# A selective scan's decay exponents from differences of cumulative sums, held in three 16-bit parts

## What was changed

The exponent from s to t becomes the difference of two cumulative sums, S[t] - S[s]. The sums are taken once, in `ssm_inputs`, with tokens along the columns (`turned_sums`), and cut into three 16-bit parts. They are stored to DRAM and read back in two layouts: `at_t`, 12 rows of -1 signs and 3 rows of sums of t, and `at_s`, 12 rows of sums of s and 3 rows of ones. One 16-bit product of these 15 rows gives all four heads of a tile; a second one of a scaled identity (256) and a mask (-128 where t < s) pushes the unwanted half far below zero. The product by GpSimd in the scan (`decays`) is gone, and a is held above -120.

```diff
+class Sums:
+    PARTS = 3
+    HEADS = PARTS * NH
+    ROWS = HEADS + PARTS
+    FIRST = 4
+    def __init__(self, nc, sb):
+        self.at_s, self.at_t = sb("sums_s", [self.ROWS, NT, P], F16), sb("sums_t", [self.ROWS, NT, NH * P], F16)
+        self.diag, self.early = sb("sums_diag", [P, P], F16), sb("sums_early", [P, P], F16)
+        self.dram = nc.dram_tensor("ssm_sums", [self.PARTS, NT * NH, P], F16).ap()
...
 # ssm_inputs, vector
-            nc.vector.scalar_tensor_tensor(out=a[:, :, :], in0=raw[:, :, :], scalar=-1.0,
-                                           in1=ea[:, :].unsqueeze(1).broadcast_to([P, NT, NH]),
-                                           op0=ALU.mult, op1=ALU.mult).then_inc(a_ready, 1)
+            chain(dve, dve_step, nc.vector.scalar_tensor_tensor(out=a[:, :, :], ...), 8)
+            nc.vector.tensor_scalar(a[:, :, :], a[:, :, :], -120.0, None, ALU.max).then_inc(a_ready, 1)
+            dve.wait_ge(part_step, 1)
+            chain(dve, part_step, nc.vector.tensor_tensor(rest[:, :], VB[:, 2 * P:3 * P], part[:, 0, :], ALU.subtract), 2)
+            chain(dve, part_step, nc.vector.tensor_scalar(part[:, 1, :], rest[:, :], 1.0, None, ALU.mult), 3)
+            nc.vector.tensor_tensor(part[:, 2, :], rest[:, :], part[:, 1, :], ALU.subtract).then_inc(part_step, 1)
 # ssm_inputs, sync
+            sp.wait_ge(signs, Sums.PARTS + 1)
+            sp.dma_start(sums.at_t[0:Sums.HEADS, :, :], sign[...] broadcast to NT tiles).then_inc(sums.ready, 16)
+            sp.wait_ge(part_step, 4)
+            sp.dma_start(sums.dram.rearrange("i r t -> r i t"), part[:, :, :]).then_inc(stored, 16)
+            sp.wait_ge(stored, 16)
+            sp.wait_ge(constants, 1)
+            for b in range(BATCH):
+                sp.dma_start(at_t[:, b, first, :], rows[:, b, first, :]).then_inc(sums.in_first, 16)
+            for i in range(Sums.PARTS):
+                sp.dma_start(sums.at_s[i * NH:(i + 1) * NH, :, :], cols[i]).then_inc(sums.in_first, 16)
+            for b in range(BATCH):
+                sp.dma_start(at_t[:, b, rest_of, :], rows[:, b, rest_of, :]).then_inc(sums.in_rest, 16)
 # ssm_inputs, gpsimd, ahead of its copies
+            nc.gpsimd.memset(sums.at_s[:, :, :], 1.0).then_inc(constants, 1)
+            chain(pool, signs, nc.gpsimd.memset(sign[:, :, :], 0.0), 1)
+            for i in range(Sums.PARTS):
+                chain(pool, signs, nc.gpsimd.affine_select(out=sign[:, :, :], ..., fill=-1.0, ...), i + 2)
+            nc.gpsimd.tensor_scalar(sums.diag[:, :], c.ident[:, :], 256.0, None, ALU.mult).then_inc(constants, 1)
+            nc.gpsimd.tensor_scalar(sums.early[:, :], c.upto[:, :], 128.0, -128.0, ALU.mult, ALU.add)\
+                .then_inc(constants, 1)
 # ssm_inputs, tensor
+            nc.tensor.matmul(VB[:, 2 * P:3 * P], av, c.upto[:, :], start=True, stop=True).then_inc(turned_sums, 1)
             nc.tensor.matmul(CU[:, 0:P], c.upto[:, :], av, start=True, stop=True)
 # ssm_inputs, scalar, between the logarithm and the exponentials of the sums
+            act.wait_ge(turned_sums, 1)
+            nc.scalar.copy(part[:, 0, :], VB[:, 2 * P:3 * P]).then_inc(part_step, 1)
 # ssm_scan, tensor
             def decay(r, q):
-                pe.wait_ge(am_ready, k + 1)
+                if isinstance(k, int) and k == 0:
+                    pe.wait_ge(sums.ready, 16)
+                    pe.wait_ge(sums.in_first, 16 * (BATCH + Sums.PARTS))
+                if isinstance(k, int) and k == Sums.FIRST - 1:
+                    pe.wait_ge(sums.in_rest, 16 * BATCH)
                 wait(pe, dd_ready, k)
                 for b in range(BATCH):
-                    last = nc.tensor.matmul(DB[b][:, :, :], c.after[:, :], am[:, b, :, :], start=True, stop=True)
+                    tile = bass.ds(b * TILES + k, 1)
+                    nc.tensor.matmul(DB[b][:, :, :].rearrange("p h t -> p (h t)"), sums.at_s[:, tile, :],
+                                     sums.at_t[:, tile, :], start=True, stop=False)
+                    last = nc.tensor.matmul(DB[b][:, :, :], sums.diag[:, :],
+                                            sums.early[:, :].unsqueeze(1).broadcast_to([P, NH, P]),
+                                            start=False, stop=True)
                 last.then_inc(decay_done, 1)
 # ssm_scan, gpsimd
-            def decays(r, q):
-                wait(pool, decay_done, k)
-                nc.gpsimd.tensor_tensor(am[:, :, :, :], upto, each, ALU.mult).then_inc(am_ready, 1)
-            periods(pool, ((weigh, 0), (fade, 0), (decays, 2), (masked, 1), (gate, 0), (low_weights, 0)), K)
+            periods(pool, ((weigh, 0), (fade, 0), (masked, 1), (gate, 0), (low_weights, 0)), K)
```

More of the change, by code:

```diff
@@ L1239, in moe, with ssm_inputs @@
         moe_combine(nc, c, f"{name}_comb", xT, eo, id16, store)
-def ssm_inputs(nc, c, name, xT, dt_half, a, ecum, etot):
+class Sums:
[7 more added lines that the diff above has]
+        self.dram = nc.dram_tensor("ssm_sums", [self.PARTS, NT * NH, P], F16).ap()
+        self.ready, self.in_first, self.in_rest = (nc.alloc_semaphore(f"ssm_sums_{what}")
+                                                   for what in ("ready", "in_first", "in_rest"))
+def ssm_inputs(nc, c, name, xT, dt_half, sums, ecum, etot):
     with ExitStack() as ctx:
@@ L1261, in ssm_inputs @@
         ea = sb("ea", [P, NH])
+        a = sb("a", [P, NT, NH])
+        part = ctx.enter_context(nc.sbuf_tensor(f"{name}_part", [P, Sums.PARTS, P], F16))
+        rest = sb("rest", [P, P])
+        sign = ctx.enter_context(nc.sbuf_tensor(f"{name}_sign", [Sums.HEADS, NH, P], F16))
+        turned_sums, part_step, stored, constants, signs = (
+            sem("turned_sums"), sem("part_step"), sem("stored"), sem("constants"), sem("signs"))
         ps = [ctx.enter_context(nc.psum_tensor(f"{name}_ps{i}", [P, G * P], F32)) for i in range(2)]
@@ L1321, in _ @@
             nc.vector.tensor_scalar(dt_half[:, :, :], raw[:, :, :], 0.5, None, ALU.mult)
-            nc.vector.scalar_tensor_tensor(out=a[:, :, :], in0=raw[:, :, :], scalar=-1.0,
-                                           in1=ea[:, :].unsqueeze(1).broadcast_to([P, NT, NH]),
-                                           op0=ALU.mult, op1=ALU.mult).then_inc(a_ready, 1)
+            chain(dve, dve_step, nc.vector.scalar_tensor_tensor(out=a[:, :, :], in0=raw[:, :, :], scalar=-1.0,
+                                                                in1=ea[:, :].unsqueeze(1).broadcast_to([P, NT, NH]),
+                                                                op0=ALU.mult, op1=ALU.mult), 8)
@@ new lines, in _ @@
+            nc.vector.tensor_scalar(a[:, :, :], a[:, :, :], -120.0, None, ALU.max).then_inc(a_ready, 1)
[3 more added lines that the diff above has]
+            nc.vector.tensor_tensor(part[:, 2, :], rest[:, :], part[:, 1, :], ALU.subtract).then_inc(part_step, 1)
+        @block.sync
@@ new lines, in _ @@
+        def _(sp):
+            sp.wait_ge(signs, Sums.PARTS + 1)
+            sp.dma_start(sums.at_t[0:Sums.HEADS, :, :],
+                         sign[:, :, :].rearrange("r h t -> r (h t)").unsqueeze(1)
+                         .broadcast_to([Sums.HEADS, NT, NH * P])).then_inc(sums.ready, 16)
+            sp.wait_ge(part_step, 4)
+            sp.dma_start(sums.dram.rearrange("i r t -> r i t"), part[:, :, :]).then_inc(stored, 16)
+            sp.wait_ge(stored, 16)
+            sp.wait_ge(constants, 1)
+            rows = sums.dram.rearrange("i (b k h) t -> i b k (h t)", b=BATCH, h=NH)
+            cols = sums.dram.rearrange("i (n h) t -> i h n t", h=NH)
+            at_t = sums.at_t[Sums.HEADS:Sums.ROWS, :, :].rearrange("i (b k) t -> i b k t", b=BATCH)
+            first, rest_of = slice(0, Sums.FIRST), slice(Sums.FIRST, TILES)
+            for b in range(BATCH):
[4 more added lines that the diff above has]
+                sp.dma_start(at_t[:, b, rest_of, :], rows[:, b, rest_of, :]).then_inc(sums.in_rest, 16)
@@ L1326, in _ @@
         @block.gpsimd
         def _(pool):
+            nc.gpsimd.memset(sums.at_s[:, :, :], 1.0).then_inc(constants, 1)
+            chain(pool, signs, nc.gpsimd.memset(sign[:, :, :], 0.0), 1)
+            for i in range(Sums.PARTS):
+                chain(pool, signs, nc.gpsimd.affine_select(
+                    out=sign[:, :, :], in_=sign[:, :, :], compare_op=ALU.not_equal, fill=-1.0, base=-NH * i,
+                    pattern=[[-1, NH], [0, P]], channel_multiplier=1), i + 2)
+            nc.gpsimd.tensor_scalar(sums.diag[:, :], c.ident[:, :], 256.0, None, ALU.mult).then_inc(constants, 1)
@@ L1329, in _ @@
+            nc.gpsimd.tensor_scalar(sums.early[:, :], c.upto[:, :], 128.0, -128.0, ALU.mult, ALU.add)\
+                .then_inc(constants, 1)
+            pool.wait_ge(constants, 3)
             pool.wait_ge(seh_ready, 2)
@@ L1368, in _ @@
             av = a[:, :, :].rearrange("p t h -> p (t h)")
+            pe.wait_ge(seh_ready, 2)
```

(20 more changed lines are left out.)

## The computation

```python
# B, L = 2, 2048; model width 128, state 128, 4 heads of 64
proj = einsum('bld,pd->blp', rmsnorm(x), in_proj_w)      # z, x_ssm, B, C, dt_raw
x_conv = silu(conv_4_taps(x_ssm))
dt = softplus(dt_raw + dt_bias)
dA = exp(-exp(A_log) * dt)                               # one number per token and head
def step(h, inp):                                        # over the tokens
    h = h * dA_t + dtx_t[..., None] * B_t
    y_t = einsum('bhpn,bhn->bhp', h, C_t)
y = (y + D * xh) * silu(z)
return residual + einsum('bli,di->bld', y, out_proj_w)
```

## Baseline

| what | value |
|---|---|
| timed, median of 3 | 923.45 us |
| the profiled execution, its span | 923.06 us, 921.3 us |
| scan | about 57.6 to 230 us of the span |
| busy from 80 to 220 us (140 us) | TensorE 133.7, weight loads 108.2, VectorE 103.5, ScalarE 95.1, GpSimd 122.0 us |
| granted TensorE clock from 80 to 220 us | 1.00 |
| VectorE per tile: residual L1725, taps L1739 (6), z gate L1749, x gate L1757, add L1773, causal mask L1764 | 0.42, 2.71, 0.68, 0.69, 0.68, 0.41 us, in this order and without a gap over 0.1 us |
| then GpSimd: masked product L1648, gate L1673 | 2.36, 1.27 us |
| then TensorE: output product L1552 (8 matmuls) | 1.16 us |
| starts of the masked product L1648 in two successive tiles | 139.16 and 149.58 us |
| TensorE, decay of one tile: its first matmul, and the first matmul after the decay | 143.81 and 145.53 us |
| issue of a load of 128 KB by SyncE, and issue to landing | 0.33 to 0.47 us; 2.0 us |

### Profiler output for the unedited kernel

The page is one execution under the profiler, slowest core; times in us unless marked ns, Lnnn a source line. Parts: engine busy times, 40 slices in busy tenths (PEclk is TensorE's granted clock), DMA queues, the critical chain, the costliest instruction groups (busy, mean ns, idle before and its releaser), DMA issues. The chain is left out here.

```text
span 921.3 us, 18032 instructions
## 1 busy us (share of the span) xinstructions
PE 831.6 (90%) x5835; PEld 536.1 (58%) x5835; DVE 650.9 (71%) x1573; ACT 601.0 (65%) x1324; POOL 444.5 (48%) x371
## 2 busy tenths in 40 slices
PE   2659999998789999989999899998789999989998
PEld 1537777777434444756666466665344444846665
DVE  5746777766666665668886499999766665667774
ACT  2757666675357667868888545553357767868887
POOL 2128888887663212322222498988662222412222
PEclk9769999999799999989999799999899999989999
DMA  5010111111000000000000000000000000000001
GB/s 151 1 34 18 45 43 34 34 34 36 0 1 1 1 1 1 2 1 2 2 1 2 0 2 0 0 0 0 1 1 1 1 1 1 2 2 23 25 19 30
DMA packets 18558, 12.76 MB, mean 14 GB/s; under 512 B 3204, under 2 KB 17976, under 8 KB 18488
## 3 DMA queue, kind: packets, MB, share of 16 engines
q1 hardware_dynamic: 15784, 9.23, 3.5%
q0 software_dynamic: 544, 2.10, 0.7%
q10 hardware_dynamic: 2160, 0.53, 0.3%
HBM read 9.76 MB, written 2.10 MB: 13 GB/s over the span
## 5 line engine op out<-in xcount | busy, mean ns | idle before, releaser
L1210 POOL TENSOR_TENSOR moe_comb_el<-moe_comb_e,moe_comb_eh 128x512 f16<-128x512 f32 x42 | 48.6, 1157 | 167.7 <-ACT moe_comb_e L1192 167.7
L952 POOL TENSOR_TENSOR moe_disp_el<-moe_disp_e,moe_disp_eh 128x512 f16<-128x512 f32 x42 | 48.5, 1155 | 154.6 <-ACT moe_disp_e L903 154.6
L816 DVE TENSOR_REDUCE moe_disp_mx<-moe_disp_M 128x1 f32<-128x512 f32 x128 | 82.9, 685 | 35.3 <-PE moe_disp_M L686 35.3
L1188 ACT ACTIVATE moe_comb_eh<-moe_comb_L,sc 128x512 f16<-128x512 f32 x128 | 87.9, 687 | 29.2 <-PE moe_comb_L L1083 28.0
L900 ACT ACTIVATE moe_disp_eh<-moe_disp_L 128x512 f16<-128x512 f32 x128 | 76.3, 596 | 33.6 <-PE moe_disp_L L676 33.6
L1131 DVE TENSOR_REDUCE moe_comb_mx<-moe_comb_M 128x1 f32<-128x512 f32 x112 | 76.1, 685 | 22.9 <-PE moe_comb_M L1058 22.7
L1096 PE MATMUL moe_comb_O<-moe_eo,moe_comb_eh 128*128 128x129 f16 x512 | 85.4, 221 | 0.0
L1098 PE MATMUL moe_comb_O<-moe_eo,moe_comb_eh 128*128 128x128 f16 x512 | 85.3, 219 | 0.0
L1924 PE MATMUL att_CUM<-att_kv,upto 128*128 128x360 f32 (+1 forms) x192 | 79.2, 508 | 0.8 <-POOL att_kv L2006 0.3
L834 DVE TENSOR_TENSOR moe_disp_el<-moe_disp_L,moe_disp_eh 128x512 f16<-128x512 f32 x86 | 58.3, 683 | 30.7 <-ACT moe_disp_L L906 30.7
L2006 POOL TENSOR_TENSOR att_kv<-att_qk,att_vx 128x1152 f32<-128x1152 f32 x32 | 69.5, 2172 | 20.6 <-DVE att_qk L2033 18.3
(11 more groups left out here) (343 smaller groups left out, 2473.8 us busy)
## 6 DMA issues: line engine op xcount, KB each, us to landing
x_res<-in_x_dram POOLq DMA_DIRECT2D x2, 1024.0 KB, 11.9
ssm_ew<-in_Wg SPq DMA_DIRECT2D x16, 128.0 KB, 2.0
ssm_ew<-in_Wu SPq DMA_DIRECT2D x16, 128.0 KB, 2.2
ssm_ew<-in_Wd SPq DMA_DIRECT2D x16, 128.0 KB, 2.3
out<-x_res SPq DMA_DIRECT2D x16, 128.0 KB, 1.8
se_nat<-in_slot_embeds ACTq DMA_DIRECT2D x1, 512.0 KB, 5.2
wp_nat<-in_in_proj_w SPq DMA_DIRECT2D x1, 384.0 KB
wout_nat<-in_out_proj_w SPq DMA_DIRECT2D x1, 128.0 KB
```

The source lines that it names most:

```text
L816: last = nc.vector.tensor_reduce(mx[:, j, c4:c4 + 1], MB[i % 2][:, :], AX.X, ALU.max).then_inc(maxed, 1)
L1188: nc.scalar.activation(eh[:, n % RING, :], LB[n % BANKS][:, :], ACT.Exp, bias=c.sc[:, k:k + 1])\
```

## Timing with the edit

New time over old: 1.0092, so slower.

The changed kernel takes 931.64 us (median of 4 runs, 930.14 to 932.86) against 924.04 us for the kernel before; the ratio is 1.0092, with a 95% interval of 1.0076 to 1.0107, which is 7.0 to 9.9 us; the two medians differ by 7.6 us. The kernel before was timed again beside the experiments, and their ratios are to these runs: 924.12 us for the first three (median of 21 runs, of which one took 4657 us and is left out of the ratios) and 922.75 us for the last two (7 runs). The profiled execution took 931.80 us, with a span of 930.0 us against 921.3 us.

What follows compares the result with a forecast made beforehand. It took a ring over VectorE, GpSimd and TensorE to bound the scan at 10.4 us a period, with TensorE just under it. Nothing gained in the scan and 5.6 us added at the border gave 929 us, range 926 to 932.5.

Steps and rivals of the forecast that it cites:

- this gap: Between the two blocks, last VectorE product to the scan's first matmul, 3.0 us before: forecast 5.6 us longer.
- Its parts: Border: limit 0.2, product 0.6, copy 0.3, three VectorE steps 1.0, store issue 0.4, landing 2.0, seven issues 2.8: 7.3 us.
- a cheaper decay: Scan: GpSimd's 1.9 us product goes and TensorE's decay halves, both off the ring; no gain worth counting.
- a ring: Scan: waits linking VectorE, GpSimd's masked product and gate, and TensorE's output product set the period, 10.4 us.
- The strongest way to the other side: Scan: TensorE's own order limits each period; 16 times 0.86 us saved, less 5.6, 915 us; chance of faster 0.09.
- the start of the scan: Scan's first tiles: no term of their own; the scan was to keep its period.
- the constants are made while GpSimd was idle: First block: making the constants on idle GpSimd was given no cost.
- The four 16-bit passes of a tile: Scan, TensorE: four half-precision passes of 512 columns keep half of the decay's 1.7 us, 0.85 us.

Runs made afterwards that it cites:

- the first three: Changed kernel with seven loads moved into the scan's block, 927.38 us; with constants one block earlier, 928.55; kernel before with scan's half alone, 924.52.
- the last two: GpSimd's masked product done for one sequence of the two: on the changed kernel 917.46 us, on the kernel before 910.28 us.

## Review

### Why the kernel became slower, and what the prediction had right and wrong

**The main cause: the added work stands at a border where every engine waits.** The cumulative sums are taken, cut into three 16-bit parts, stored to DRAM and loaded again at the end of the first block, and the scan's block starts only when SyncE has issued the last of seven loads. From the product that makes a to the scan's first matmul it is 8.01 us instead of 2.99: 5.02 us more. With only the seven loads moved into the scan's block this gap fell by 3.60 us, and the ratio to the kernel before from 1.0092 to 1.0043 (927.4 us). The prediction had named this gap and forecast 5.6 us. Its parts measured: from the end of that product to the last step that cuts the sums into 16-bit parts 2.3 us (2.1 forecast), from the store's issue to the first load 1.78 (2.4), the issue of seven loads 2.39 (2.8); in all 6.5 us against 7.3. With the loads moved, 1.42 us of the gap stay. By the trace ScalarE ends the block there, and its load of a table of functions (1.28 us), which ran ahead of the sums in the kernel before, now stands behind its copy of them; the prediction had no term for it. The Trainium skill (DMA: Bandwidth & Descriptors, Anatomy of one DMA — SWDGE (gpsimd) path) says of a DMA issued by GpSimd that it costs about 2.0 us before any bytes count, most of it the receipt of the write; this store, issued by SyncE, is near it with 1.8 us from issue to landing.

**The scan gained nothing from a cheaper decay, as forecast.** The forecast was that a ring sets the period: on VectorE residual, taps, gates, sum and mask, on GpSimd the masked product and the gate, on TensorE the output product, 10.4 us in all. From the second masked product to the sixteenth it is 145.52 us in both kernels, although GpSimd lost 1.9 us of work a tile. The kernel before with the scan's half of the change alone took 924.5 us, ratio 1.0010 (0.9997 to 1.0023). With GpSimd's masked product done for one sequence of the two (1.08 us less) the period fell in both kernels alike, from 10.39 us a tile to 9.68 before the change and 9.67 after it. In the changed kernel a second chain through ScalarE's copy of B and the projections takes over there. And these two kernels still lay 7.2 us apart, so the loss is not in the period.

**The strongest way to the other side, that TensorE's own order sets the period and the time goes to 915 us, did not come true.** TensorE was busy 133.7 of 140 us, and it still was not the limit: with the halved product it did the same work, 32-bit decay included, in 9.68 us a tile instead of 10.39. So at least 0.7 us of room a tile was hidden in a busy share of 95%, more than the 0.47 us that TensorE showed as a wait. At 9.68 us it was busy 130.0 of 130 us and showed no wait, so there it may be the limit.

**The steps that failed: two terms that the sum put at nothing.** The forecast added up to 5.6 us, all of it at the border; 7.6 us by the medians and 8.7 us between the profiled spans were measured, although the border took less than forecast. The missing terms are the constants (1.75 us) and the start of the scan (1.25 us).

**The first: "the constants are made while GpSimd was idle" was taken as free.** GpSimd was idle, but VectorE was not. GpSimd's memset of 15x4096 ran from 24.84 to 28.34 us, and VectorE's next operation of one tensor and a scalar, which took 0.18 us before, took 3.00 us and ended 0.05 us after the memset. VectorE lost 2.73 us there, and some more under GpSimd's smaller constants. A part of it was taken up by later waits, and the product that makes a came 31.24 us after VectorE's first operation of the block instead of 29.49: 1.75 us. With all of the constants made one block earlier it was back at 29.36 us, and the kernel took 928.6 us (ratio 1.0056). The Trainium skill (SBUF — State Buffer, Who interferes with whom) has the mechanism: VectorE in a two-port mode, which `tensor_scalar` can enter, and GpSimd hold one pair of ports for a whole instruction, and the other blocks; an operation of two SBUF inputs blocks only against a GpSimd instruction that reads SBUF. The trace agrees with both: the `tensor_scalar` ended with the memset, and the three operations of two inputs ran at 0.21 us during it, as a memset only writes. One operation of two inputs took 0.64 us instead of 0.22 while GpSimd made the signs, with an instruction that reads.

**The second: the start of the scan was to take as long as before.** The second masked product comes 10.10 us after the first instead of 8.85. Two windows of the changed kernel (TensorE busy us first; granted clock is the third figure from the end) show what runs there:

```profile
70.00:74.00 4.00, 1.55 (x10) 1.13 (x11) 3.83 (x8) 2.14 (x5) 0.00 (x0) 0.67 0.00 0
74.00:78.00 4.00, 3.87 (x19) 2.63 (x18) 0.42 (x2) 1.72 (x5) 2.35 (x1) 0.50 0.00 0
```

The clock is at its lower level, 0.50 or 1.2 GHz, just where the second tile's projections run, each 256 columns 0.21 us after the one before; in the kernel before they are 0.11 us apart, at 1.00 (2.4 GHz) from 66 to 70 us:

```profile
66.00:70.00 4.00, 2.33 (x20) 1.91 (x21) 1.88 (x4) 2.68 (x5) 1.90 (x2) 1.00 0.00 0
```

The kernel before with the cheap decay alone has the slow stretch too: 0.50 from 66 to 70 us and 10.09 us to the second masked product. With the loads moved, and with the constants moved, it is 10.09 and 10.10 us; in the kernel before with the halved product, which has the 32-bit decay, it is 8.85 us. So these 1.25 us go with the decay and not with the later start, in one profile of each kernel. That the shorter burst of matmuls is the reason is my reading, not shown. Nor does the whole time show it clearly: the kernel before with the cheap decay alone took 924.5 us against 924.1, an interval of -0.3 to 2.1 us.

**One size was off, at no cost.** The four 16-bit passes of a tile were forecast at 0.85 us of TensorE and take 1.18 (151.62 to 152.80 us), against 1.72 for the 32-bit decay: 0.54 us less, not 0.87. It cost nothing, as they are off the ring.

**The scan's end stays open.** There the changed kernel is 1.87 us longer (17.35 us against 15.48 from the sixteenth masked product to GpSimd's first operation of the MoE), with the clock at 0.50 from 236 to 242 us where it had been 1.00 for most of it. This end took 15.19 us in the changed kernel with the constants moved and 17.90 with the loads moved, so the change does not always bring it. The kernel before has one profile, which does not show whether it ever has the longer end. The rest of the kernel gave 0.90 us back.

**In sum.** 5.0 us at the border, 1.75 from the held VectorE, about 1.3 at the scan's first tiles and about 0.7 net in the rest, the scan's end above all, make the 8.7 us between the spans. Undone one at a time, the loads and the constants gave back 4.3 and 3.1 us by the medians (0.49 and 0.36% by the ratios), each uncertain by more than 1 us; both were not undone together.

### What to carry to other kernels

Write the ring before counting busy time: an engine that is busy 95% of a stretch can still be off the path, and work taken from it, or from a GpSimd that waits in the ring, bought nothing here, even with a link of the ring 1.08 us shorter. Work that is paid once is not small if it stands between two blocks: a store, its landing and a row of DMA issues there are serial, and loads that only the second block reads belong behind the border, where they hide. Before work is put on an idle GpSimd, look at what VectorE does in the same microseconds: here a memset of 3.5 us held a 0.2 us operation until it ended. And a copy put into ScalarE's order can push a table load of 1.28 us from idle time onto the path.

### What the runs showed that I had not expected

- GpSimd's memset of 15x4096 16-bit elements took 3.50 us and held VectorE's `tensor_scalar`, which took 3.00 us; the `scalar_tensor_tensor` behind it ended with it (2.91 us against 0.18).
- Four 16-bit passes of 512 columns with alternating weights start 0.32 us apart at a granted clock of 1.00, where passes of 256 columns are 0.11 us apart: each weight load (0.09 to 0.10 us) starts only with its own pass, 0.31 us after the pass ahead, while in the projections it starts one pass ahead. An estimate from these rows: 512 columns take 0.22 us at the projections' pace, and the unhidden load is the rest. The 15-row pass is as long as the 128-row one (385 and 389 ns).
- The recorded clock and the pace can disagree: in the changed kernel, after TensorE had been idle, the window from 62 to 66 us reads 1.00, yet the projections of 256 columns there are 0.21 us apart, the pace of the lower level. The mean clock of this profiled execution, 0.973, is also above that of the three other runs of the kernel (0.953 to 0.955), though its time is not shorter.

```profile
62.00:66.00 4.00, 1.86 (x9) 1.34 (x10) 0.00 (x0) 0.00 (x0) 0.58 (x2) 1.00 0.56 108
```

```profile
64.32 0.42 PE L73 MATMUL ssm_ZB<-ssm_xT,wph 128*128 128x256 f16 x1
64.53 0.42 PE L74 MATMUL ssm_ZB<-ssm_xT,wpl 128*128 128x256 f16 x1
```
